# Two of three reciprocal square roots moved from GpSimd to VectorE in an attention and mixture-of-experts kernel

## What was changed

`r1` of image n + 1 and `r_rms` of image n are computed together on VectorE, from one 128x2x8 operand `spread`: an addition of the small constant, an initial guess from the bits of the value, and two improving steps (`guess` is five operations, `improve` five). The first image's `r1` and the last image's `r_rms` are computed alone. `r2` stays a power step on GpSimd. The constant `rms_eps` and the semaphores `s_r1` and `s_rms` go; `s_root` takes their place. Buffers and semaphores are left out of the diff below.

```diff
@@ -56,10 +56,10 @@
 ACT_SLOT = {"x_tok0": 1.5, "x_tok1": 3.25, "qkv": 15.75, "exp_q": 34, "exp_k": 34.25, "q_ch0": 41, "ctx_t": 42,
             "q_ch1": 42.5, "square0": 47, "square1": 48, "square2": 49, "exp": 76.5}
 DVE_SLOT = {"bn1_0": 3, "bn1_1": 5, "stats1": 7, "inverse": 11.5, "gx": 24.5, "k_part": 25.25, "q_max": 26.75,
-            "q_shift": 28, "k_max": 29.5, "k_shift": 31.5, "q_sum": 36, "q_norm": 37.75, "ctx": 40.25, "mix": 44.5,
+            "q_shift": 28, "k_max": 29.5, "k_shift": 31.5, "q_sum": 36, "q_norm": 37.75, "ctx": 40.25, "mix": 44.5, "root_first": 7.5, "root_a": 50.5, "root_b": 50.75,
             "norm0": 54, "norm1": 55, "norm2": 56, "x1": 58, "bn2_0": 59.5, "bn2_1": 60.75, "stats2": 62,
             "logits": 66.75, "scores": 72.25, "xf0": 78, "xf1": 79.25, "pick": 83, "place": 87.5, "table": 89}
-POOL_SLOT = {"r1": 9, "rms": 51, "r2": 64, "send": 91}
+POOL_SLOT = {"r2": 64, "send": 91}
 SEND_STEP = FETCH_STEP = 1.25
 
 LOAD_X = -12
...
@@ -69,9 +69,21 @@
 SCALE, ADD, JOIN = 4, 6, 7.5
 
 
+HALF_EXP = 1595932665.0
+NEWTON = (0.703952253 * 2.38924456, 0.703952253)
+
+
 def at(n, slot):
 
     return START[n] + round(4 * PACE[n] * slot) / 4
+
+
+def root_slot(n, part):
+
+    if n < 0:
+        return at(0, DVE_SLOT["root_first"])
+    own = at(n, DVE_SLOT[f"root_{part}"])
+    return own if n == BATCH - 1 else max(own, at(n + 1, DVE_SLOT["stats1"]) + 0.25)
 
 
 def group_of(n):
...
@@ -129,6 +141,11 @@
         eng.wait_ge(sem, value)
 
 
+def roots(n):
+
+    return 0 if n < 0 else 10 + 11 * n
+
+
 def uses_before(q, r):
 
     return (q - r + RING - 1) // RING
...
@@ -457,16 +474,6 @@
             pool.iota(block_i[:, :], pattern=[[1, MAX_BLOCKS]], base=0, channel_multiplier=0).then_inc(s_index, 1)
 
             def power(n, g):
-                if g == at(n, POOL_SLOT["r1"]):
-                    wait(pool, s_qkv, n * TILES)
-                    pool.wait_ge(s_st1, n * ST1 + ST1)
-                    pool.tensor_tensor(r1[:, :], st1[:, 4, :], minus_half[:, :], ALU.pow).then_inc(s_r1, 1)
-                if g == at(n, POOL_SLOT["rms"]):
-                    wait(pool, s_y, n * 3)
-                    pool.wait_ge(s_ss, (n + 1) * TILES)
-                    pool.tensor_tensor(ss[:, 1, :], ss[:, 0, :], rms_eps[:, :], ALU.add).then_inc(s_rms, 1)
-                    pool.wait_ge(s_rms, n * 2 + 1)
-                    pool.tensor_tensor(r_rms[:, :], ss[:, 1, :], minus_half[:, :], ALU.pow).then_inc(s_rms, 1)
                 if g == at(n, POOL_SLOT["r2"]):
                     wait(pool, s_xf, n * 2)
                     pool.wait_ge(s_st2, n * ST2 + ST2)
...
@@ -530,14 +537,14 @@
                                    ab[:, BANK_OF[f"X{h}"], :], ACT.Copy).then_inc(s_x_tok, 1)
                 for t in [t for t in range(TILES) if g == at(n, ACT_SLOT["qkv"] + 1.1 * t)]:
                     if t == 0:
-                        act.wait_ge(s_r1, n + 1)
+                        act.wait_ge(s_root, roots(n))
                         act.wait_ge(s_const, POOL_CONSTS)
                         wait(act, s_gate_x, n)
                         wait(act, s_c_mm, n)
                         wait(act, s_q_tr, n * 2)
                     act.wait_ge(s_qkv_mm, n * TILES + t + 1)
                     act.activation(qkv[:, t, 0:QKV], ab[:, BANK_OF[f"Q{t}"], 0:QKV], ACT.Copy,
-                                   scale=r1[:, t:t + 1]).then_inc(s_qkv, 1)
+                                   scale=root[:, 0, t:t + 1]).then_inc(s_qkv, 1)
                 if g == at(n, ACT_SLOT["exp_q"]):
                     act.wait_ge(s_q_sub, n + 1)
                     q = qkv[:, :, Q_COL:K_COL]
...
@@ -556,11 +563,11 @@
                     take_q(n, 1)
                 for h in [h for h in range(3) if g == at(n, ACT_SLOT[f"square{h}"])]:
                     if h == 0:
-                        wait(act, s_rms, n * 2)
+                        act.wait_ge(s_root, roots(n))
                     act.wait_ge(s_fin, n * 3 + h + 1)
                     for k, t in enumerate(F_TILES[h]):
                         act.activation(square[:, t, :], ab[:, BANK_OF[f"F{h}"], k * WIDE:k * WIDE + P], ACT.Square,
-                                       accum_out=ss[:, 0, t:t + 1]).then_inc(s_ss, 1)
+                                       accum_out=ss[:, t:t + 1]).then_inc(s_ss, 1)
                 if g == at(n, ACT_SLOT["exp"]):
                     act.wait_ge(s_gate, n * GATE + 2)
                     act.activation(gate[:, 2, :, :], gate[:, 1, :, :], ACT.Exp).then_inc(s_gate_exp, 1)
...
@@ -682,17 +689,24 @@
                 for h in [h for h in range(2) if g == at(n, DVE_SLOT[f"bn1_{h}"])]:
                     dve.wait_ge(s_x_tok, n * 2 + h + 1)
                     if h == 0:
-                        wait(dve, s_r1, n)
+                        wait(dve, s_root, roots(n - 1))
                     for t in range(h * HT, (h + 1) * HT):
                         last = dve.bn_stats(bn1[:, t, :], x_tok[:, n % 2, t, :])
                     if h == 1:
                         last.then_inc(s_st1, 1)
                 if g == at(n, DVE_SLOT["stats1"]):
                     dve.wait_ge(s_st1, n * ST1 + 1)
+                    wait(dve, s_inverse, n)
                     stats1(n * ST1)
+                if n == 0 and g == root_slot(-1, "a"):
+                    root_first()
+                if g == root_slot(n, "a"):
+                    root_guess(n)
+                if g == root_slot(n, "b"):
+                    root_end(n)
                 if g == at(n, DVE_SLOT["inverse"]):
-                    dve.wait_ge(s_r1, n + 1)
-                    dve.tensor_tensor(inverse[:, :], st1[:, 4, :], r1[:, :], ALU.mult).then_inc(s_inverse, 1)
+                    dve.wait_ge(s_root, roots(n))
+                    dve.tensor_tensor(inverse[:, :], spread[:, 0, :], root[:, 0, :], ALU.mult).then_inc(s_inverse, 1)
                 if g == at(n, DVE_SLOT["gx"]):
                     dve.wait_ge(s_qkv, (n + 1) * TILES)
                     dve.wait_ge(s_inverse, n + 1)
...
@@ -745,18 +759,18 @@
                 for h in [h for h in range(3) if g == at(n, DVE_SLOT[f"norm{h}"])]:
                     tiles, count = F_TILES[h], len(F_TILES[h])
                     if h == 0:
-                        dve.wait_ge(s_rms, n * 2 + 2)
+                        dve.wait_ge(s_root, roots(n + 1))
                         wait(dve, s_join, (n - X1_RING + 1) * 2)
                         wait(dve, s_logits, n * 3)
                     bank = ab[:, BANK_OF[f"F{h}"], :]
                     for k, t in enumerate(tiles):
                         dve.scalar_tensor_tensor(
                             out=x1_tok[:, n % X1_RING, t, :], in0=bank[:, k * WIDE:k * WIDE + P],
-                            scalar=r_rms[:, t:t + 1], in1=g_out_bc[:, :], op0=ALU.mult, op1=ALU.mult)
+                            scalar=root[:, 1, t:t + 1], in1=g_out_bc[:, :], op0=ALU.mult, op1=ALU.mult)
                     dve.tensor_tensor(
                         gate_f[:, tiles[0]:tiles[0] + count, :],
                         bank[:, 0:count * WIDE].rearrange("p (t c) -> p t c", c=WIDE)[:, :, P:WIDE],
-                        r_rms[:, tiles[0]:tiles[0] + count].unsqueeze(2).broadcast_to((P, count, EXPERTS)),
+                        root[:, 1, tiles[0]:tiles[0] + count].unsqueeze(2).broadcast_to((P, count, EXPERTS)),
                         ALU.mult).then_inc(s_y, 1)
                 x1 = x1_tok[:, n % X1_RING, :, :]
                 if g == at(n, DVE_SLOT["x1"]):
...
@@ -801,6 +815,51 @@
                 if g == at(n, DVE_SLOT["table"]) and n + 1 in FIRST + (BATCH,):
                     make_plan(group_of(n))
 
+            def guess(v, y, t, step, base):
+
+                then(dve.tensor_scalar(t.bitcast(I32), v.bitcast(I32), 1, None, ALU.logical_shift_right), step, base + 1)
+                then(dve.tensor_scalar(y.bitcast(I32), t.bitcast(I32), -1.0, HALF_EXP, ALU.mult, ALU.add), step, base + 2)
+                then(dve.tensor_tensor(t, y, y, ALU.mult), step, base + 3)
+                then(dve.scalar_tensor_tensor(out=t, in0=t, scalar=-NEWTON[1], in1=v, op0=ALU.mult, op1=ALU.mult),
+                     step, base + 4)
+                dve.scalar_tensor_tensor(out=y, in0=t, scalar=NEWTON[0], in1=y, op0=ALU.add, op1=ALU.mult).then_inc(step, 1)
+
+            def improve(v, y, t, u, out, step, base):
+
+                then(dve.tensor_tensor(t, y, y, ALU.mult), step, base + 6)
+                then(dve.tensor_tensor(t, t, v, ALU.mult), step, base + 7)
+                then(dve.tensor_scalar(u, t, 0.375, -1.25, ALU.mult, ALU.add), step, base + 8)
+                then(dve.tensor_tensor(u, u, t, ALU.mult), step, base + 9)
+                dve.scalar_tensor_tensor(out=out, in0=u, scalar=1.875, in1=y, op0=ALU.add, op1=ALU.mult).then_inc(step, 1)
+
+            def root_rows(n):
+
+                return slice(1, 2) if n == BATCH - 1 else slice(0, 2)
+
+            def root_first():
+                dve.wait_ge(s_st1, ST1)
```

(44 more changed lines are left out.)

## What the kernel has to compute

```python
def rmsnorm(x, g):
    inv = rsqrt(sum(x * x, axis=1) + 1e-12)
    return x * inv * (g * 128 ** 0.5)

def conv(x):                                  # x: 16 x 128 x 1024
    q, k, v = W_qkv @ rmsnorm(x, g_norm)      # 4 heads of 32
    q, k = softmax(q, over the 32), softmax(k, over the positions)
    out = W_out @ ((k @ v.T) @ q * 32 ** -0.5) + b_out
    return rmsnorm(out, g_out)

x = x + conv(layernorm_over_channels(x))
t = tokens(x); xf = layernorm(t)
probs = softmax(xf @ gate_w + gate_b); cw = the top 2 of them, else 0
t = t + sum over e of cw[:, e] * (gelu(xf @ W1[e] + b1[e]) @ W2[e] + b2[e])
```

## The kernel as it stood

| | before |
|---|---|
| median of 3 runs | 923.37 us |
| the profiled execution | 920.88 us |
| its span | 919.1 us |
| mean granted TensorE clock | 0.884 |
| PE (TensorE) busy, instructions | 669.9 us, 3979 |
| DVE (VectorE) busy | 535.3 us |
| ACT (ScalarE) busy | 516.5 us |
| POOL (GpSimd) busy | 599.8 us |
| sends (rows_in), 256 of them | 258.0 us, 1008 ns each |
| fetches (y_rows), 256 of them | 255.3 us, 997 ns each |
| starts of the `r_rms` power step: 4th, 8th and 16th image | 153.1, 340.5, 729.1 us |

### Profiler output for the unedited kernel

The page is one execution under the profiler, slowest core; times in us unless marked ns, Lnnn a source line. Parts: engine busy times, 40 slices in busy tenths (PEclk is TensorE's granted clock), DMA queues, the critical chain, the costliest instruction groups (busy, mean ns, idle before and its releaser), DMA issues. The chain is left out here.

```text
span 919.1 us, 15263 instructions
## 1 busy us (share of the span) xinstructions
PE 669.9 (73%) x3979; PEld 560.2 (61%) x3979; DVE 535.3 (58%) x1839; ACT 516.5 (56%) x1382; POOL 599.8 (65%) x602
## 2 busy tenths in 40 slices
PE   4555437888878788788788787979798868769600
PEld 2433417676758676767677676768586756658500
DVE  3585974657658566767576756857585635122211
ACT  1433335655567494857566665757575836357532
POOL 1117577263477887687877787677777777777174
PEclk9778768999999899899989997989999998899955
DMA  6300136667576678676767776766756687879522
GB/s 171 113 23 26 40 95 210 185 178 227 174 233 185 214 211 242 201 225 215 230 189 246 230 215 202 216 210 201 249 180 212 213 260 223 253 218 311 178 77 66
DMA packets 120862, 173.44 MB, mean 189 GB/s; under 512 B 20792, under 2 KB 82888, under 8 KB 120776
## 3 DMA queue, kind: packets, MB, share of 16 engines
q1 hardware_dynamic: 103352, 138.65, 48.9%
q0 software_dynamic: 16384, 33.59, 12.4%
q10 hardware_dynamic: 1040, 0.21, 0.2%
HBM read 112.86 MB, written 62.14 MB: 190 GB/s over the span
## 5 line engine op out<-in xcount | busy, mean ns | idle before, releaser
L484 POOL DMA_INDIRECT rows_in<-xf_tok,row_of x256 | 258.0, 1008 | 147.0 <-issue 75.3
L498 POOL DMA_INDIRECT y_rows<-rows_out,row_back x256 | 255.3, 997 | 96.1 <-issue 77.5
L1058 PE MATMUL y_ps<-wb,hid 128*128 128x128 f32 x1472 | 213.6, 291 | 46.0 <-DVE yb L932 31.3
L1058 PEld LDWEIGHTS y_ps<-wb,hid 128*128 128x128 f32 x1472 | 198.0, 203 | 75.1 <-ACT hid L594 37.0
L1048 PE MATMUL h_ps<-xt,wb 128*128 128x256 f32 x736 | 202.5, 400 | 0.0
L594 ACT ACTIVATE hid<-h_ps,wb 128x256 f32<-128x256 f32 x368 | 159.7, 479 | 64.3 <-PE h_ps L1048 63.1
L932 DVE TENSOR_TENSOR yb<-y_ps,wb 128x256 f32<-128x256 f32 x184 | 77.0, 419 | 140.6 <-PE y_ps L1058 140.0
L1048 PEld LDWEIGHTS h_ps<-xt,wb 128*128 128x128 f32 x736 | 136.8, 203 | 20.3 <-issue 0.6
L539 ACT ACTIVATE qkv<-ab,r 128x392 f32<-128x392 f32 x128 | 74.8, 589 | 101.5 <-PE ab L981 72.5
L588 ACT ACTIVATE xt<-t_ps 128x256 f32<-128x256 f32 x184 | 71.3, 387 | 98.1 <-PE t_ps L1039 97.9
L981 PE MATMUL ab<-wqkv_t,x_sb 128*128 128x392 f32 x256 | 109.1, 543 | 19.1 <-DVE gate_f L756 18.1
(11 more groups left out here) (165 smaller groups left out, 921.4 us busy)
## 6 DMA issues: line engine op xcount, KB each, us to landing
wb<-experts SPq DMA_DIRECT2D x184, 321.0 KB
xb<-rows_in SPq DMA_DIRECT2D x184, 128.0 KB
rows_out<-yb SPq DMA_DIRECT2D x184, 128.0 KB
rows_in<-zeros SPq DMA_DIRECT2D x78, 128.0 KB, 2.2
x_sb<-in_x_dram SPq DMA_DIRECT2D x16, 512.0 KB, 3.7
out_dram<-out_sb SPq DMA_DIRECT2D x32, 256.0 KB, 2.7
rows_in<-xf_tok,row_of POOLq DMA_INDIRECT x256
y_rows<-rows_out,row_back POOLq DMA_INDIRECT x256
```

Source lines behind the costliest of these rows:

```text
L484: pool.indirect_dma_start(out=rows_in[group_of(n) % 2], out_offset=bass.IndirectOffsetOnAxis(ap=row_of[:, n % X1_RING, k, t:t + 1], axis=0 ...
L498: pool.indirect_dma_start(out=y_rows[:, r, k, :], out_offset=None, in_=rows_out[p % OUT_BUFS][0:BLOCKS[p] * ROWS, :], in_offset=bass.Indir ...
L1058: last = pe.matmul(y_ps[:, i * P:(i + 1) * P], hid[:, q % 2, k, i * P:(i + 1) * P], wb[:, r, HIDDEN + k * CH:HIDDEN + (k + 1) * CH], start ...
```

## Forecast, written ahead of the run

GpSimd was taken to set the pace from about 300 to 800 us (47.6 us per image), with TensorE next: 47 us instead of 49, 1.6 us saved by nine or ten images, 15 us, so 908 us, range 892 to 922.

## Measured

The kernel after takes 881.79 us (median of 10 runs, 878.34 to 887.33) beside 922.8 us for the one before on the same chip (median of 10, 919.94 to 924.46). The profiled execution's span is 879.8 us (before 919.1), its mean granted TensorE clock 0.913 (before 0.884).

The account below looks back on a forecast made before the run.

Parts of the forecast that it names:

- its sum: GpSimd per image: two power steps (1.68 + 1.73), the addition (0.20) and the wait (1.3) go, 4.9 us.
- TensorE is next: From about 300 to 800 us: TensorE limits the image period to 47 us instead of 49, saving 1.6 us per image.
- The start stays: The kernel's start, before GpSimd sets the pace from about 300 us, was to keep its time.
- The end: The last 120 us of the kernel were to keep their time.
- The eleven operations on VectorE: Eleven dependent small operations per image on VectorE, about 0.2 us each with the gap, 2.2 us; VectorE 66% busy there.
- the prediction's way to the other side: VectorE's wait for squares delays block outputs PE needs; 1 us more per image on TensorE's path gives 935 us; slower 0.10.

## Looking back

### Why the prediction was right in its direction and wrong in its size

**The cause of the gain.** GpSimd's own time per image sets the image period in the second half of the kernel before, and the change takes 3.6 us of power steps with an addition and 1.1 us of waiting for the squares out of it. With that work put back on constants, while the two roots stayed on VectorE, the kernel took 912.7 us instead of 881.8; with the two old waits as well, 928.2 us, which is the kernel before (922.8) and a little more. So where the roots are computed brought nothing by itself. The prediction named this mechanism and sized it rightly: 4.9 us per image by its sum, 4.7 by the measured rows.

**The step that failed.** The prediction then cut the gain to a third: "TensorE is next", with a period of 47 us instead of 49, so 1.6 us per image (its two rounded figures differ by 2). The period became 45.3 us and 3.1 us were saved per image, 24.7 us in the last eight images where 1.6 each would have been 12.8. With the third root off GpSimd too the kernel took 861.5 us with a period of 44.2 us, and TensorE executed 1815 matmuls in 320 us where the kernel before executed 1601; 47 us was no limit of TensorE at all. The 47 us came from the four images before 340 us, a stretch taken to be free of GpSimd because its busy share was 58%. It wasn't free: when GpSimd's load and waits were removed, the period from the 4th to the 8th image fell from 47.2 to 45.2 us, (346.79 - 157.86) / 4 to (335.27 - 154.51) / 4; with the load put back it was 45.8, with the waits too 47.1 us. The same window had shown 546 matmuls in 100 us, a period of 44 us, and that nearer figure was set aside for the wrong average. It was no limit either: 1815 in 320 us are 567 in 100. The next limit, by the rows of these two kernels, is rather VectorE's part of the chain, whose table of target rows GpSimd's first send of an image already waits for in 9 of 10 images (0.5 us per image after, 1.0 us with the third root off GpSimd). An engine's idle share and the period of a stretch with many mutual waits aren't its capacity.

**"The start stays": wrong.** 11.5 of the 39.3 us of span were gained before the 8th image's residual addition, at 335.27 us instead of 346.79. With GpSimd's work put back that point was at 341.79 us, with the waits too at 347.17 us. So this part comes from GpSimd as well, by work and waits in about equal shares, although it was only 55 to 58% busy from 100 to 300 us before. The 0.3 us of issue between two DMAs isn't in the busy share, and a power step in the middle of a row of sends delays all that follow; that this is why so low a share still costs time is a reading that no run isolates.

**The end.** It stayed, as forecast, but for 3.1 us.

**The eleven operations on VectorE.** About 2.2 us per image was right for their duration. That they cost nothing in the change holds only because the second statistics had been ready long before GpSimd took them, which the prediction didn't look at; so far it was luck. The same pair of instructions for one image, the last operation of the second statistics on VectorE and GpSimd's step for `r2` (start, duration), before:

```profile
497.79 0.17 DVE L823 TENSOR_TENSOR st<-st 128x8 f32<-128x8 f32 x1
```

```profile
504.50 1.67 POOL L473 TENSOR_TENSOR r<-st,minus_half 128x8 f32<-128x8 f32 x1
```

and after:

```profile
479.20 0.17 DVE L882 TENSOR_TENSOR st<-st 128x8 f32<-128x8 f32 x1
```

```profile
479.59 1.68 POOL L480 TENSOR_TENSOR r<-st,minus_half 128x8 f32<-128x8 f32 x1
```

Between them were 6.5 us, and 0.2 us are left. Over the last nine images the gap was 5.6 to 6.7 us before; after it alternates between 0.1 to 0.2 and 2.9 us. In every other image the reserve is used up. A second set of the same eleven operations between squares and norms cost nearly its full price (914.8 us, 33 more, with GpSimd waiting 2.3 us per image for the statistics), while the same set behind the statistics cost 2 us (884.1 us). So the place counts, and not VectorE's time. This was the prediction's way to the other side with its mechanism nearly right, VectorE's list delaying another engine; but the engine delayed was GpSimd and not TensorE, and the change itself stopped just short of it.

**What was given back.** The sum allowed 4.7 us per image and 3.1 came. The difference is in the issues with their gaps: 32 x (1.366 - 1.316) = 1.6 us per image. Of it 1.3 us is duration, 1.007 us per issue before and 1.047 after, and the rest waiting inside the gaps. The prediction took an issue's duration as fixed.

**What stays open.** Putting back work and waits ends 6 us above the kernel before. The kernel with both put back still has the eleven operations on VectorE and its issue with gap takes 1.340 instead of 1.316 us, 0.8 us per image; how much of the 6 us each explains wasn't tried. Nor is it shown why the doubled set cost 33 us where an average reserve of 1.5 us per image was left at the statistics. At VectorE's table of target rows there was hardly any left, and with the doubled set GpSimd waited 0.8 us per image there instead of 0.5; how far that accounts for it wasn't tried. What held the period at 45.2 us between the 4th and the 8th image, where GpSimd was only 54% busy after the change, is open too.

### What to carry to other kernels

Before naming the engine that is next, take its best rate in any stretch (here 546 matmuls in 100 us) as the least that it can do, and not the average of a stretch with mutual waits as the most. Add up an engine that issues DMAs by instruction time, gaps and waits: after the change only 0.5 of GpSimd's 45.3 us per image was a wait, where the busy share showed 77%. And look at gaps that the profile puts down to issuing when they are longer than the usual one: here those of up to 2.08 us were waits for another engine's table. For work that is to move to another engine, look at the place and not only at the busy share: the gap between a result and the first engine that takes it tells how much fits in for nothing (6.5 us before, 0.2 us in every other image after).

### What the runs showed of the hardware

GpSimd's indirect DMA issues took longer in the faster kernels. From 350 to 670 us one took 1.007 us on average before, 1.024 and 1.025 with GpSimd's work put back without and with the waits, and 1.047 after. VectorE's busy share as such is not what they follow: it was busy 244.0 of these 320 us after and 259.5 with the second set of small operations in its later place, and an issue took 1.047 us in both. Nor is it the whole distribution that moves: most issues stay at 0.95 us. From 300 to 720 us, 22 of 279 issues before and 33 of 299 after were longer than 1.25 us, and their excess over 0.96 us was 11.6 and 23.6 us, 1.3 and 2.5 us per 32 issues. All 22 and all 33 overlapped a VectorE operation that reads two operands from SBUF (128x512 or 128x1024); of the shorter ones only 54 of 257 and 48 of 266 did. The issues that began inside such an operation took 1.32 us on average before and 1.38 after (31 and 44 of them), the others 0.97 and 0.98. One of them, in the timeline of the kernel after:

```profile
475.06 1.98 POOL L491 DMA_INDIRECT rows_in<-xf_tok,row_of  x1 [0.30 <-issue]
```

```profile
474.99 1.21 DVE L778 TENSOR_TENSOR x_tok<-x_tok 128x1024 f32<-128x1024 f32 x1
476.23 0.87 DVE L784 BATCH_NORM_STATS2 bn<-x_tok 128x6 f32<-128x128 f32 x4
```

The issue begins 0.07 us behind the addition and ends 0.84 us after it, about what an issue takes alone. The Trainium skill, "SBUF — State Buffer", section "SBUF: two separate sides", says that VectorE and GpSimd share one pair of ports as an exclusive lock, and that a VectorE operation with two inputs in SBUF takes it only against a GpSimd operation that reads SBUF. These rows agree with it, if the issue counts as such a reader (it takes its row numbers from a tile in SBUF); no run here isolated it.

A power step of 128x8 took GpSimd 1.63 to 1.79 us on average in each group of rows, whereas most dependent small operations on VectorE, 128x16 ones among them, started 0.2 us behind one another, so that both roots together took VectorE 2.2 us, little more than one of them took GpSimd.

The granted TensorE clock rose with the pace, without a change to TensorE's work: 0.91 from 350 to 670 us before, 0.97 after, 0.98 with `r2` off GpSimd, so more of that time at the 2.4 GHz level and less at 1.2 GHz. TensorE was idle less: 263.9, 269.6 and 274.7 us busy of 320. The mean of the down projection's matmul fell from 291 to 282 ns. This follows the pace in these runs; it was not tested as a cause.
